# Exponentials of the first attention: four instructions of 512 keys a head, or two of 1,024

## The diff under test

ScalarE takes the exponentials of a head in two instructions, over banks 0 and 1 and over banks 2 and 3, with one sum for each. Each adds 2 to `exp_done`, so that TensorE's waits stay as they are written. It waits for the turn of both chunks of the head before.

```diff
-        sums = keep("sums", [P, XH, NCH])
+        sums = keep("sums", [P, XH, NCH // 2])
...
-            def exponentials(n, j):
+            def exponentials(n, half):
+                both = slice(2 * half, 2 * half + 2)
                 act.wait_ge(max_done, n + 1)
                 if n > 0:
-                    act.wait_ge(pt_ps, NCH * (n - 1) + j + 1)
-                act.activation(probs[:, j, :], PS[:, j, :], ACT.Exp, bias=negmax[:, n:n + 1],
-                               accum_out=sums[:, n, j:j + 1]).then_inc(exp_done, 1)
+                    act.wait_ge(pt_ps, NCH * (n - 1) + both.stop)
+                act.activation(probs[:, both, :], PS[:, both, :], ACT.Exp, bias=negmax[:, n:n + 1],
+                               accum_out=sums[:, n, half:half + 1]).then_inc(exp_done, 2)
...
-                for j in range(NCH):
-                    exponentials(n, j)
+                exponentials(n, 0)
+                exponentials(n, 1)
```

## What the kernel has to compute

```python
q = (x @ Wq).reshape(B, Nq, H, D)
k = (context @ Wk).reshape(B, Nkv, H, D)
v = (context @ Wv).reshape(B, Nkv, H, D)
sim = jnp.einsum('bihd,bjhd->bhij', q, k) * SCALE
attn = jax.nn.softmax(sim, axis=-1)
out = jnp.einsum('bhij,bjhd->bihd', attn, v).reshape(B, Nq, H * D)
return out @ Wo + bo
```

## Where the time went without the edit

| | us |
|---|---|
| median of 3 runs (lowest, highest) | 253.37 (252.91, 285.15) |
| the profiled execution | 253.5 |
| its span, slowest core | 251.8 |
| spans of the 8 cores | 250.7 to 251.8 |
| granted TensorE clock, every core | 1.000 |
| TensorE (PE) busy | 241.7 (96%) |
| TensorE weight load (PEld) busy | 196.9 (78%) |
| VectorE (DVE) busy | 137.4 (55%) |
| ScalarE (ACT) busy | 121.1 (48%) |
| the 32 exponentials of line 684 | 21.6, 686 ns each |

### Its profile

One profiled execution on the slowest core, in us unless ns is written; L12 is line 12 of the kernel. 1 busy time (PEld: TensorE's weight loads), 2 busy tenths in 40 slices (PEclk: granted clock), 3 DMA queues, 4 the chain that ended last, 5 costly groups with the idle time before them and its releaser, 6 DMA issues.

```text
span 251.8 us, 4501 instructions; the slowest of 8 cores (250.7 to 251.8 us)
## 1 busy us (share of the span) xinstructions
PE 241.7 (96%) x1783; PEld 196.9 (78%) x1783; DVE 137.4 (55%) x288; ACT 121.1 (48%) x284; POOL 52.3 (21%) x67
## 2 busy tenths in 40 slices
PE   7999999999999999999999999889999998999995
PEld 7878889888888788888887877666689787794762
DVE  0469363837045777666724496454457464347342
ACT  2168356356253667777734443861341432466210
POOL 1000600000000000000460406049909601243000
PEclk9999999999999999999999999999999999999999
DMA  5995700000000400099499976062008989999800
GB/s 132 254 315 77 236 0 4 1 0 0 3 0 0 167 0 3 11 268 297 117 295 315 265 231 213 3 193 98 3 1 277 310 179 285 274 251 279 287 3 10
DMA packets 24037, 35.59 MB, mean 141 GB/s; under 512 B 4208, under 2 KB 10432, under 8 KB 24016
## 3 DMA queue, kind: packets, MB, share of 16 engines
q1 hardware_dynamic: 23584, 34.52, 46.6%
q10 hardware_dynamic: 432, 0.79, 1.0%
HBM read 35.24 MB, written 0.07 MB: 140 GB/s over the span
## 4 chain that ended last, share of the span: by engine, by line
PE 86%; DVE 7%; ACT 4%; issue 2%; POOL 0%; DVEq 0%; POOLq 0%; ACTq 0%
PE PS L1415 72%; PE PS L1440 11%; PE PS L2058 3%; ACT c_p L847 1%; DVE c_pt_lo L980 1%; DVE bn L953 1%; DVE c_max L1270 1%; DVE negmax L1016 0%; ACT c_pt_hi L627 0%; DVE a_p L1360 0%; DVE a_p L1359 0%; DVE a_dot L1344 0%; ACT probs L684 0%; DVE gate_junk L1173 0%; DVE ct_lo L980 0%
## 5 line engine op out<-in xcount | busy, mean ns | idle before, releaser
L980 DVE TENSOR_TENSOR kst<-PS,kst 64x512 fp32r<-64x512 f32 x32 | 22.0, 689 | 23.4 <-ACT kst L627 22.8
L627 ACT ACTIVATE kst<-PS 64x512 fp32r<-64x512 f32 x32 | 19.0, 594 | 12.9 <-PE PS L1415 12.4
L684 ACT ACTIVATE probs<-PS,negmax 128x512 f32<-128x512 f32 x32 | 21.6, 686 | 4.9 <-DVE negmax L1019 4.9
L569 POOL CAST gwv_hi<-gwv 128x512 fp32r<-128x512 f32 x4 | 2.4, 611 | 90.8 <-DMA gwo<-in_L_attn_Wo 90.8
L1016 DVE TENSOR_REDUCE negmax<-PS 128x1 f32<-128x1024 f32 x16 | 19.2, 1219 | 2.0 <-PE PS L1415 2.0
L1415 PE MATMUL PS<-wkv_hi,ct_hi 128*128 128x512 f32 x48 | 19.1, 397 | 0.0
L1415 PE MATMUL PS<-wkv_lo,ct_hi 128*128 128x512 f32 x48 | 18.7, 390 | 0.0
L1415 PE MATMUL PS<-wkv_hi,ct_lo 128*128 128x512 f32 x48 | 18.7, 390 | 0.0
L1415 PE MATMUL PS<-ct_hi,wkv_hi 128*128 128x512 f32 x48 | 18.0, 396 | 0.3 <-DVE wkv_lo L980 0.3
L1440 PE MATMUL PS<-ident,probs 128*128 128x128 f32 x128 | 18.0, 273 | 0.0
L1415 PE MATMUL PS<-ct_lo,wkv_hi 128*128 128x512 f32 x48 | 17.9, 394 | 0.0
(11 more groups left out here) (378 smaller groups left out, 525.8 us busy)
## 6 DMA issues: line engine op xcount, KB each, us to landing
e_val<-in_L_ffn_values SPq DMA_DIRECT2D x4, 1024.0 KB, 13.2
cx<-in_ctx SPq DMA_DIRECT2D x2, 1536.0 KB, 11.3
ctx_in<-in_ctx SPq DMA_DIRECT2D x3, 768.0 KB, 8.3
wq_x<-in_L_xattn_Wq SPq DMA_DIRECT2D x1, 1024.0 KB, 14.1
wo_x<-in_L_xattn_Wo SPq DMA_DIRECT2D x1, 1024.0 KB, 6.5
gwv<-in_L_attn_Wv SPq DMA_DIRECT2D x1, 1024.0 KB, 7.9
gwg<-in_L_attn_Wg SPq DMA_DIRECT2D x1, 1024.0 KB, 12.4
gwo<-in_L_attn_Wo SPq DMA_DIRECT2D x1, 1024.0 KB, 14.3
```

The lines of the kernel that those rows point to most:

```text
L627: return act.activation(out_ap, in_ap, ACT.Copy, scale=scale)
L684: act.activation(probs[:, j, :], PS[:, j, :], ACT.Exp, bias=negmax[:, n:n + 1], accum_out=sums[:, n, j:j + 1]).then_inc(exp_done, 1)
L980: return dve.tensor_tensor(out_ap, full, high.bitcast(F32), ALU.subtract)
```

## Expected

TensorE was taken to bound the stretch; 0.42 us for head 0, 0.06 for head 1 and 0.8 to 1.05 for the rest, the last head roughly even, were netted to +1.2 us: 254.5 us, range 253.2 to 255.8.

## Timing with the edit

The edit cost 0.54% of the run time.

The changed kernel takes 254.9 us (median of 7 runs), the kernel before 253.4 (7 runs); the ratio is 1.0054, with a 95% interval of 1.0040 to 1.0067. By the ratio it is 1.4 us slower, with 1.0 to 1.7 us inside the interval: slower, but within 2%.

The account below looks back on a forecast made before the run.

Parts of the forecast that it names:

- ScalarE saves 0.5 us a head and none of it is on the path: ScalarE's exponentials: four, 2.7 us a head, become two of 1.11 us, 2.2 in all; ScalarE has idle time anyway.
- Head 0 loses 0.42 us, since TensorE is already idle: Head 0: TensorE's start moves from 0.93 to about 1.35 us after the exponential began, all 0.42 us lost.
- Head 1 loses 0.06 us and the later heads 0.8 to 1.05, 0.1 and 0.25 by turns, as the slack ahead of the first score is smaller than the delay: TensorE's scores in later heads: first-bank releases at 101.62 and 107.48 cost about 0.1 and 0.25 us, 0.35 a pair.
- The loop goes over the turn, VectorE's copy and the maxima: First attention, once per head: turn, VectorE's copy, two maxima, bias, next head's exponentials, next score; nearly as long as TensorE's work.
- The last head regains as much as it loses, net 0: Last head: part of TensorE's 0.5 us in two waits for exponentials is regained, roughly paying for its own first wait.
- Sum of 1.2 us: Whole kernel: net +1.2 us from 0.42 for head 0, 0.06 for head 1, some 0.8 to 1.05 for the rest.
- The strongest way to the other side: Later releases fall inside TensorE's own sequencing gaps, only the last head's half microsecond counts: 252.9 us; no separate chance given.

## Review

### Why the prediction was right, and where it was off

The prediction was 254.5 us, in 253.2 to 255.8; it came to 254.9. The direction and nearly the size were right, and so was the cause. The main cause of the 1.4 us is that TensorE's first score of each head waits for the exponentials of the bank that the score overwrites, and that these are now signalled together with those of the next bank, 0.42 us later. In head 0 the score starts 1.35 us after the exponential in place of 0.93. In a later head it starts after 1.26 us; a narrow exponential's read of its sum ends at 0.78 us there, so that the release, 0.05 later, would be at an estimated 0.83. Two runs show it from both sides. With only banks 0 and 1 taken in narrow instructions again, and banks 2 and 3 still in a wide one, the kernel was back at the time of before (ratio 1.0002, 0.9991 to 1.0014). With all instructions narrow but the first bank's signal given by the second exponential, it was 3.4 us slower than before (1.0136, 1.0105 to 1.0167).

Point by point:

- *ScalarE saves 0.5 us a head and none of it is on the path.* Right. From a head's first exponential to the end of the last sum's read it was 2.78 us and is 2.30; the estimate of 1.11 us for the wide instruction was met by 1,111 ns. "ScalarE: Activation LUTs" of the Trainium skill (What ACT_TABLE_LOAD costs) has about 280 ns and 0.833 ns an element for an activation with a bias from memory. From its figures the estimate is 1.13 us, and this case's slope agrees: (1,111 - 686) / 512 = 0.83 ns.
- *Head 0 loses 0.42 us, since TensorE is already idle.* Right: its idle time there went from 0.44 to 0.89 us. With wide instructions in head 0 alone, 0.39 to 0.42 us, by the core compared, had come by head 7 and the ratio was 1.0018 (1.0008 to 1.0028).
- *Head 1 loses 0.06 us and the later heads 0.8 to 1.05, 0.1 and 0.25 by turns, as the slack ahead of the first score is smaller than the delay.* The mechanism holds in every second head, and the term was too large: 0.73 us came over the six steps behind the first (a step is the time from one head's first exponential to the next head's), 0.24 a pair of heads in place of the 0.35 forecast. The sum took head 0's releases, 0.93 and 1.35 us, for the steady heads too, where they are 0.83 and 1.26, so that the slack ahead of the score was 0.1 us larger than it said. In the changed kernel's waits only four later first scores stand still for the exponentials, 1.3 us in all, part of which are gaps of 0.17 us that TensorE had there before. In the heads where the turn of the reciprocals stands ahead of the score, for which 0.1 us was forecast, it did not wait.
- *The loop goes over the turn, VectorE's copy and the maxima.* This step was incomplete. With VectorE's copy given to ScalarE the steps after head 0 fell only from 5.84 us on average to 5.79, and with the scores of chunks 0 and 1 moved ahead of the turns as well they stayed at 5.79, while TensorE's own pace, from the steps of before, is 5.72. The maxima wait for scores too, and the way from the first score over the last score to the second maximum closes the loop at 5.79 us with the wide first pair. By the same rows it would be an estimated 5.79 - 0.43 - 0.05 = 5.31 us with a narrow one, below 5.72, which fits the kernel before. No run took that way apart by itself: that the later heads lose by the late signal is shown, that they lose it round this loop is read from the timelines.
- *The last head regains as much as it loses, net 0.* Nearly so: from its first exponential to TensorE's first product with the output weights it took 5.51 us in place of 5.56. On core 1, where the prediction read its 0.5 us of waits, they became 1.0 us, since head 7's bias came late there for a reason that the kernel before shows too (below).
- *Sum of 1.2 us.* In the stage 1.16 us came, which is closer than the terms deserve: as written they add to 0.42 + 0.06 + 0.8 to 1.05 = 1.28 to 1.53 us with nothing from the last head, the last head gave back 0.05, and the later heads cost less than forecast. The clock says 1.4, with 1.2 inside its interval. In the runs behind the ratios (30 of the kernel before, 6 of the changed one) the mean span of a core grew from 251.2 to 252.25 us, by 1.05, and the mean span of the slowest core from 251.7 to 253.05, by 1.3. So the stage accounts for a usual core, and 0.2 to 0.3 us lie in how far the slowest one stands out; why it stands out more is open.

The strongest way to the other side, that the delay would vanish in gaps of TensorE's sequencing, did not happen: the gap that the trace names "issue" ahead of the later heads' first scores was 0.17 us in the kernel before, and at the four scores that now wait the idle time was 0.28 to 0.37.

### What to carry to other kernels

An instruction that is made wider to save its overhead also makes its first consumer wait for the last of its elements. Before merging, read the release of the first part, not the engine's busy time: here a saving of 0.48 us a head on an engine with idle time was worth nothing, and a signal 0.42 us later cost 1.2 us in this stage. Where merging is wanted, merge the parts that are needed last: with only banks 2 and 3 taken together the kernel was neither slower nor faster (ratio 1.0002). And a loop over several engines often has more than one way round: if taking one piece out gains little, look at what its successor waits for next.

### What the runs showed of the hardware

A sum taken along with an activation is read by an instruction of its own, 0.19 to 0.21 us, that overlaps the exponential by some 0.1 us, and the signal to TensorE comes behind that read: the score's weights were loaded 0.05 us after its end in the run with the late signal.

An exponential of 1,024 keys starts 0.24 us after the start of the instruction that makes its bias, one of 512 keys 0.19 us after. Core 7 of the kernel after:

```profile
111.77 0.16 DVE L1020 TENSOR_TENSOR negmax<-negmax 128x1 f32<-128x1 f32 x1
...
112.01 1.11 ACT L685 ACTIVATE probs<-PS,negmax 128x1024 f32<-128x1024 f32 x1 [0.47 <-DVE negmax L1020]
```

The same core of the kernel before:

```profile
111.21 0.16 DVE L1019 TENSOR_TENSOR negmax<-negmax 128x1 f32<-128x1 f32 x1
...
111.40 0.69 ACT L684 ACTIVATE probs<-PS,negmax 128x512 f32<-128x512 f32 x1 [0.42 <-DVE negmax L1019]
```

The other steady heads on cores 2, 5 and 7 have 0.24 to 0.25 and 0.19 to 0.20 us. So 0.05 us of each step seems to belong to the wide form itself. It shows only where a wide one stands first.

In the last head the joining of the two maxima, 128x1 from two operands in SBUF, took 0.16 us on most cores and up to 0.97 on some, in the kernels before (0.40 to 0.78 on three cores) and after (0.24 to 0.97 on three) alike. The timeline of core 1 of the kernel after:

```profile
122.84 0.61 POOL L569 CAST gwv_hi<-gwv 128x512 fp32r<-128x512 f32 x1 [91.14 <-DMA gwo<-in_L_attn_Wo]
...
123.53 1.27 POOL L570 TENSOR_TENSOR gwv_lo<-gwv,gwv_hi 128x512 fp32r<-128x512 f32 x1
...
123.85 0.97 DVE L1020 TENSOR_TENSOR negmax<-negmax 128x1 f32<-128x1 f32 x1
```

It ends at 124.82, with GpSimd's TENSOR_TENSOR at 124.80; on core 2 of the kernel before the same instruction took 0.78 us and ended at 122.57, GpSimd's at 122.55. "SBUF — State Buffer" of the Trainium skill (SBUF: two separate sides) says that the two engines share a pair of ports. When a VectorE operation with two SBUF inputs and a GpSimd one that reads SBUF both want it, whichever starts first has it for its whole length, and the other waits. These rows agree. The wait is 0.8 of the 1.3 us by which core 1's span, 253.3 us, exceeds the 252.0 of a usual core in the profiled run.
